# Three products and three additions of the coupled features in another order on VectorE

**Trace summary.** One profiled execution on the slowest core, in us unless ns is written; L12 is line 12 of the kernel. 1 busy time (PEld: TensorE's weight loads), 2 busy tenths in 40 slices (PEclk: granted clock), 3 DMA queues, 4 the chain that ended last, 5 costly groups with the idle time before them and its releaser, 6 DMA issues.

```text
span 1665.4 us, 28402 instructions; the slowest of 8 cores (1653.2 to 1665.4 us)
## 1 busy us (share of the span) xinstructions
PE 1567.9 (94%) x8284; PEld 734.1 (44%) x8284; DVE 1066.9 (64%) x1988; ACT 949.6 (57%) x1459; POOL 327.4 (20%) x866
## 2 busy tenths in 40 slices
PE   4888999999999799999999999999999999999994
PEld 2443444444434344444444444444444444444453
DVE  5967675566564775747465675757365667776677
ACT  2675688775787624352525152433515677777775
POOL 2441233321223320101111010201120010111123
PEclk9999999999999999999999999999999999999997
DMA  8775148363197862332324133322332114334224
GB/s 203 184 222 140 44 105 194 70 176 108 45 203 157 264 180 53 90 112 83 121 69 135 39 136 55 120 63 91 90 122 55 26 52 128 115 113 127 76 77 177
DMA packets 162021, 192.44 MB, mean 116 GB/s; under 512 B 116944, under 2 KB 124112, under 8 KB 160592
## 3 DMA queue, kind: packets, MB, share of 16 engines
q1 hardware_dynamic: 140768, 111.18, 25.4%
q0 software_dynamic: 21104, 79.44, 16.4%
HBM read 100.16 MB, written 78.64 MB: 107 GB/s over the span
## 4 chain that ended last, share of the span: by engine, by line
PE 77%; DVE 8%; ACT 5%; issue 4%; DMA 3%; POOL 1%; DVEq 0%; ACTq 0%; POOLq 0%; SPq 0%
PE ps L525 15%; PE ps L607 12%; PE ps L513 12%; PE ps L671 7%; PE ps L686 6%; PE ps L596 6%; PE ps L704 5%; PE ps L535 4%; PE ps L582 3%; PE ps L690 2%; PE ps L636 2%; DMA x_ring<-hs 2%; DMA x_d<-xr 1%; PE ps L544 1%; ACT tq_a L933 1%
## 5 line engine op out<-in xcount | busy, mean ns | idle before, releaser
L525 PE MATMUL ps<-h_a,w 128*128 128x512 bf16 x768 | 172.7, 381 | 10.8 <-ACT h_a L947 9.6
L895 ACT ACTIVATE xtok<-xr,st_nmr,st_r 128x1024 bf16<-128x1024 f32 x32 | 39.7, 1240 | 231.1 <-POOL st_nmr L1828 230.2
L1111 ACT ACTIVATE ebuf<-ps 128x512 bf16<-128x512 f32 x128 | 75.7, 595 | 139.5 <-PE ps L607 135.9
L525 PE MATMUL ps<-h_c,w 128*128 128x512 bf16 x672 | 150.5, 379 | 5.0 <-ACT h_c L947 4.9
L513 PE MATMUL ps<-xt,w 128*128 128x512 bf16 x512 | 133.6, 384 | 1.9 <-DVE w L1289 1.9
L1120 ACT ACTIVATE s_bf<-s_f 128x512 bf16<-128x512 f32 x208 | 120.7, 618 | 11.9 <-PE ps L690 11.9
L1784 POOL TENSOR_SCALAR tmp<-mv 128x1 f32<-128x1 f32 (+2 forms) x56 | 13.0, 232 | 582.2 <-DVE mv L1231 580.3
L525 PEld LDWEIGHTS ps<-h_a,w 128*128 128x128 bf16 x768 | 74.0, 98 | 106.6 <-issue 21.0
L671 PE MATMUL ps<-wmo,sq 128*128 128x512 bf16 x512 | 120.3, 383 | 0.0
L1579 DVE TENSOR_TENSOR s_f<-s_f,ps 128x512 f32<-128x512 f32 x192 | 120.1, 680 | 0.3
L607 PE MATMUL ps<-xt,wq_sb 128*128 128x512 bf16 x512 | 118.6, 379 | 0.0
(11 more groups left out here) (260 smaller groups left out, 2963.0 us busy)
## 6 DMA issues: line engine op xcount, KB each, us to landing
x_d<-xr POOLq DMA_DIRECT2D x64, 512.0 KB, 4.1
xr<-x_d SPq DMA_DIRECT2D x60, 512.0 KB, 3.5
x_ring<-hs SPq DMA_DIRECT2D x32, 512.0 KB, 10.5
xr<-hs SPq DMA_DIRECT2D x32, 512.0 KB, 5.1
xn_d<-xtok POOLq DMA_DIRECT2D x64, 256.0 KB, 4.1
out<-xr POOLq DMA_DIRECT2D x24, 512.0 KB, 3.2
sk_d<-sk SPq DMA_DIRECT2D x7, 1024.0 KB, 4.5
out<-xr SPq DMA_DIRECT2D x8, 512.0 KB, 3.0
```

Source lines behind the costliest of these rows:

```text
L525: i = te.matmul(out=ps[:, bks[et], :], lhsT=w2[:, kt, et * 128:(et + 1) * 128], rhs=ffn[ph]["h1"][:, kt, :], start=(kt == 0), stop=(kt == ...
L1111: s.activation(out=ebuf[:, n % 2, :], in_=ps[:, bk, :], func=AF.Exp).then_inc(*e_ok.up(n))
```

**Timings so far.**

| | before |
|---|---|
| time, median of 3 (lowest to highest) | 1664.63 us (1660.71 to 1665.52) |
| the profiled execution: time / span of its slowest core | 1666.93 us / 1665.4 us |
| PE busy | 1567.9 us (94%) |
| VectorE (DVE) busy | 1066.9 us (64%) |
| ScalarE (ACT) busy | 949.6 us (57%) |
| chain that ended last | PE 77%, DVE 8%, ACT 5%, issue 4%, DMA 3% |

**Task.**

```python
out = x
for _ in range(3):
    h = gelu(out @ w1 + b1); h = gelu(h @ w2 + b2); h = gelu(h @ w3 + b3)
    tf = sigmoid(h @ w4 + b4)                       # one number per token
    coupling = 0.1 + adaptive_range * ((0.7 * gf + 0.3 * tf) - 0.5) * 2.0
    out = out + coupling * twist(out)               # twist: quarters exchanged, some negated
```

**Modification.**

`coupled` runs a list of eight steps. The list goes from m0 a0 m1 m2 a1 m3 a2 a3 to m0 a0 m1 a1 m2 a2 m3 a3 (m a product, a an addition, the number the pair). `last_coupled`, for the last block of phase C, keeps the old list under another name. The two fillers stay behind a0.

```diff
-COUPLED = [("mult", 0), ("add", 0), ("mult", 1), ("mult", 2), ("add", 1), ("mult", 3), ("add", 2),
-           ("add", 3)]
+COUPLED = [(op, p) for p in range(4) for op in ("mult", "add")]
+LAST_COUPLED = [("mult", 0), ("add", 0), ("mult", 1), ("mult", 2), ("add", 1), ("mult", 3),
+                ("add", 2), ("add", 3)]
...
             term = p1 if k == 1 else u
-            for op, p in COUPLED:
+            for op, p in LAST_COUPLED:
                 if op == "mult":
                     i = v.tensor_tensor(out=half_of(pair(term, p), h), in0=half_of(pair(vv, p), h),
                                         in1=cb, op=ALU.mult)
```

**After the run.** Change in run time: -0.15%.

| | before | after |
|---|---|---|
| time, median of 20 runs | 1665.51 us | 1661.68 us |
| ratio after / before (95% interval) | | 0.9985 (0.9978 to 0.9992) |
| profiled execution: time / span of its slowest core | 1666.93 / 1665.4 us | 1661.71 / 1660.1 us |
| VectorE busy | 1066.9 us | 1074.8 us |
| TensorE's idle time before layer 2, until the Gelu of a pair (phases A + C) | 9.6 + 4.9 us | 6.7 + 3.3 us |

The ratio is worth 2.5 us (0.0015 x 1665.5), with an interval of 1.3 to 3.7 us; it leaves out disturbed runs, the medians don't. The change gains, but little: less than 0.3%.

The account below looks back on a forecast made before the run. It took TensorE's layer 2 wait for pair 1's Gelu as the limit: 0.4 us won less 0.25 us returned keeps 0.15 us a block, 2.3 us over 15 blocks. It predicted 1662.0 us, between 1655 and 1668.

Parts of the forecast that it names:

- additions of pairs 1, 2, 3: VectorE, coupled cycle: starts after the first product behind the fillers move from 1.21, 2.4, 3.0 to 0.80, 2.2, 3.6 us.
- TensorE idles 14.5 us over 26 waits: TensorE before layer 2: idle until pair 1's Gelu; up to 0.4 us a cycle to win, 10.4 us at most.
- 0.25 us of VectorE's later end: VectorE, next cycle's coupling: of the 0.6 us later end, an estimated 0.25 us arrives; Gelus in a row hide part.
- a block keeps 0.15 us: Second coupled cycle: pair 1 comes only 0.4 - 0.25 = 0.15 us earlier, which is what a block keeps.
- 15 blocks at 0.15 us: Whole kernel: 2.3 us gained over 15 blocks, a little more where VectorE has room, giving 1662 us.
- The other side: Pair 3's addition ends layer 2 or holds evictions in all 30 coupled cycles: 7.5 us, 1672 us; chance of slower 0.16.

**Why the prediction was right, and where its sum was rough.**

A coupling here is VectorE's list of four products and four additions that makes the first layer of a block's second or third cycle; a block of 512 tokens has two, and TensorE's layer 2 follows each. The copy is ScalarE's copy of `kt` out of PSUM, for which VectorE's eviction of a later block's u and v waits.

The main cause: the new order starts the addition of pair 1 0.42 us earlier in each coupling, but it ends VectorE's list 0.6 us later. In the second coupling of a block the earlier addition takes 0.41 us of TensorE's waits at layer 2, and the block keeps that. In the first, where the fillers are evictions, the win is worth nothing: the second coupling starts when VectorE is free, and 0.24 us of the later end reaches it. So a block keeps 0.41 - 0.24 = 0.17 us, and the kernel is 2.5 us faster (ratio 0.9985, 0.9978 to 0.9992).

- *VectorE starts an independent instruction 0.60 us, a dependent one 0.80 us behind the last; additions of pairs 1, 2, 3 move from 1.21, 2.4, 3.0 to 0.80, 2.2, 3.6 us.* Held: in the kernel after they start at 0.79, 2.19 and 3.59 us.
- *TensorE idles 14.5 us over 26 waits for the Gelu of pair 1, and a coupling by itself would win up to 0.4 us.* The 0.4 us held: with the new order in the second coupling alone a block of phase C was 0.43 us shorter, and layer 2 there ran without a stop. The reading of the waits did not: three of them, 2.20, 0.87 and 1.19 us in blocks 0 and 1 of phase A, stand before the matmuls of pair 0, so that 23 waits of 10.2 us in all are for pair 1. The forecast goes by 0.4 us a coupling and does not use the 14.5 us.
- *0.25 us of VectorE's later end reaches the next coupling by the last Gelu, the copy behind it and the evictions.* Held: the second coupling came 18.12 instead of 17.88 us behind the first, 0.24 us later. The path was shown by moving the copy ahead of the last three Gelus: the same order then had the second coupling at 16.92 us and the block at 48.09 us. The 0.25 us was put down as an estimate without its working, but the rows bear it out: before, the three Gelus behind pair 0 ran without a gap and the last began 4.13 us behind the product of pair 1; after, it waits for its addition and begins 4.37 us behind that product.
- *So a block keeps 0.15 us.* Measured 0.17 us in blocks 1 to 5 of phase C, to 0.02 us. With the new order in the first coupling alone the block was 0.23 us longer than before: that half is a loss by itself, as the step implies. That the second coupling hands nothing on in its turn, the prediction took without a row; the runs showed it, as the next block's first coupling waits for the tanh, with 0.53 us of VectorE's idle time before it.
- *15 blocks at 0.15 us make 2.3 us, a little more where VectorE has room.* The sum came out, the even spread did not, so that it came this near is in part luck. In phase A blocks 2, 4 and 6 kept 0.16 to 0.19 us each. Block 5, where TensorE also folds weights, went from 25.96 to 25.56 us between its couplings, handed nothing on and kept 0.8 us. Blocks 3 and 7, which make no u and v for another, did not change (17.76 to 17.75 and 15.90 to 15.91 us). TensorE had no wait to lose there: in the kernel before, its 32 matmuls of layer 2 already ran in one piece of 7.07 us in all four of these couplings. From the second coupling of block 0 to that of block 7 phase A went from 364.92 to 363.14 us (-1.8). Phase C, from its first coupling to the first of its last block, went from 340.1 to 340.4 us on the eight cores to 339.1 to 339.2 us on five of them (about -1.2) and 337.8 to 337.9 us on three; why these three gained more is open.
- *The other side: the addition of pair 3 ends layer 2 or the evictions everywhere, 7.5 us slower.* It holds back the evictions, by way of the last Gelu and the copy, but only the first coupling of a block hands that on, 0.23 us a block by itself; the second coupling's win outweighs it.

The half of the change that hands nothing on is worth more than the whole, 0.43 us a block against 0.17. Its time, 0.9950 of the one before (0.9911 to 0.9990), is too scattered to tell the two apart by itself.

**What to carry to other kernels.**

When a producer feeds its consumer in pieces, an order that brings the piece the consumer waits for forward and the last piece back is worth what lies behind each: here 0.41 us of wait won at once, 0.24 us handed to the next round by a copy that stood behind the last piece in another engine's queue. Look at what each engine has queued behind the last piece before counting the gain, and see whether it can go into a gap that is already there; with the copy in such a gap the same order gained 0.82 us a block instead of 0.17. And measure such small effects by the distance between one marker row and its next occurrence, which repeated to 0.02 us where the times scatter by several us.

**What the runs showed of the hardware.**

On VectorE a 128x1024 bf16 addition that waits for the product just ahead of it started 0.79 to 0.80 us after that product, one with another instruction between them 0.60 us after that instruction: 0.2 us for each wait on the instruction just ahead, 0.6 us for the three of the new order. The Trainium skill, "VectorE: DVE Perf Modes", section "The DRAIN you can't avoid", says of eight `tensor_copy` operations in a row that with a semaphore after each of them "the semaphore costs nothing extra here". For these products and additions this trace does not agree, and the measurement decides. Were the waits free here too, the new order would hand nothing on, and by an estimate from the two kernels with the copy moved ahead, where the order's gain stayed whole, a block would gain about twice 0.41 us.

Each `tensor_tensor` is shown 0.68 to 0.69 us long though the next starts 0.60 us after it. The Trainium skill, "Perfetto Trace Analysis", section "Optimizing Scalar/DVE Operations", says that part of an instruction's profiled time overlaps with the next instruction, and the trace agrees. It also shows in VectorE's busy time, which went up by 7.9 us (1066.9 to 1074.8) with no instruction more: by an estimate from these rows, three more waits in each of 30 couplings undo 90 overlaps of 0.085 us, 7.7 us in all.
